# Expert stage of a mixture-of-experts and attention kernel: down product in plain fp32 with standing weights, attention weights split later

## The chip, the cores and the metric

The kernel runs on one core of one Trainium2 chip. The metric is the device time of one execution in microseconds (us), the median of several. A profile of one execution gives the duration of each instruction, who waited for whom, and the traffic of the DMA engines. Engines: TensorE (PE; its weight loads are PEld), VectorE (DVE), ScalarE (ACT), GpSimd (POOL), SyncE (SP, which here only issues DMAs; SPq in the rows).

## What is computed

x has 8 batches of 512 tokens of 512 numbers, all fp32 (4096 tokens).

```python
xn  = layernorm(x)
s   = attention(xn, Wqkv, out_w)            # 16 heads of 32
# routing: sigmoid scores, 3 of 8 groups, 4 of 32 experts per token, weights sum to 2.5
# every expert takes at most C = 160 tokens, in order
Xp  = xn[slots_token].reshape(32, 160, 512)
G   = einsum('ecd,edi->eci', Xp, W_gate)    # d = 512, i = 256
U   = einsum('ecd,edi->eci', Xp, W_up)
Y   = einsum('eci,eid->ecd', silu(G) * U, W_down)
moe = scatter_add(slots_token, Y * slots_w) + shared_expert(xn)
out = x + s * silu(moe)
```

## The kernel before

It has three stages, one after the other: tokens_phase, experts_phase, attention_phase. Each is a block in which every engine has its own program, written out by hand, and semaphores tie them together. An engine works its program strictly in order, and so does SP: a DMA that stands behind a wait in SP's program is issued after that wait.

The tokens stage goes over the 8 batches: layernorm, routing, the shared expert. fp32 products are made there from three products of fp32r parts (high x high, low x high, high x low): ACT copies a tile to fp32r (the high part) and DVE subtracts that copy from the tile (the low part). Beside this the tokens stage splits the attention weights, 0.5 MB per batch: wb_raw is loaded by SP (L236 to L239), split by ACT (L374) and DVE (L576), and stored to wb_hi and wb_lo in HBM by SP (L245, L246).

The expert stage goes over 32 experts. Per expert, SP loads 1 MB of gate and up weights (load_gu, L769 and L770, into one of two raw_gu buffers) and 0.5 MB of down weights (load_dn, L775, into one of two raw_dn buffers). POOL gathers the 160 token rows into one of three xs buffers (L797) and adds the results to acc_rows by an indirect DMA (L807). On TensorE, loop e runs gate_up(e+1), turn(e+2), down(e):

- turn (L898): 8 transposes bring the gathered rows into tpe, and ACT's x_copy (L830) copies them to xt.
- gate_up (L910): 16 plain fp32 matmuls, each with 128x128 weights from raw_gu standing and 160 columns of xt moving, into one of two gup buffers in PSUM. Then ACT's silu (L835) and DVE's hidden (L876).
- down (L923): 12 fp32r matmuls with he_hi or he_lo standing and 512 columns of dn_hi or dn_lo moving. The split needs ACT's split_dn (L826), DVE's dn_part (L869), ACT's hid_high (L839) and DVE's he_lo (L878). The result yp has tokens on partitions, so ACT scales it by each token's share into ys (L862).

load_gu(e) waits for gate_up(e-2), load_dn(e) for the split of expert e-2. SP's loop also loads what the attention stage needs first (load_next, L784 and L1625): w_hi after expert 3, w_lo in four parts in loops 26 to 29, xT_hi and xT_lo of batch 0 (1 MB each) in loops 28 and 29, and the biases in loop 30.

The attention stage starts when the last scatter and these loads have landed.

Of the kernel before, what the change touches and what calls it, by code (L numbers as in the profile page):

```python
# [13 lines left out]
P = 128  # L14
# [30 lines left out]
def tokens_phase(nc, consts, x, router_wT, e_bias, gateT, upT, downT, qkvT, outT,  # L45
                 xn_rows, acc_rows, table, wb_hi, wb_lo, xT):
# [4 lines left out]
    with ExitStack() as ctx:  # L51
# [27 lines left out]
        wb_raw = sb("wb_raw", [P, 1024])  # L79
        wb_h = sb("wb_h", [P, 1024], F32R)  # L80
        wb_l = sb("wb_l", [P, 1024], F32R)
# [73 lines left out]
        wb_loaded = sem("a_wb_loaded")  # L155
        wb_high = sem("a_wb_high")
        wb_split = sem("a_wb_split")
        pool_set = sem("a_pool_set")
        carried = sem("a_carried")
        wb_stored = sem("a_wb_stored")  # L160
# [46 lines left out]
        def _(sp):  # L207
# [20 lines left out]
            def batch(n, i, u):  # L228
# [4 lines left out]

                sp.wait_ge(wb_stored, 32 * n)
                if u == 0:
                    sp.dma_start(wb_raw[:], qkvT[bass.ts(i, P), 0:1024]).then_inc(wb_loaded, 32)  # L236
                else:
                    sp.dma_start(wb_raw[:, 0:512], qkvT[bass.ts(i, P), 1024:1536]).then_inc(wb_loaded, 16)
                    sp.dma_start(wb_raw[:, 512:1024], outT[bass.ts(i, P), :]).then_inc(wb_loaded, 16)  # L239
# [4 lines left out]
                sp.wait_ge(wb_split, n + 1)  # L244
                sp.dma_start(wb_hi[bass.ts(i, P), u * 1024:(u + 1) * 1024], wb_h[:].bitcast(F32)).then_inc(wb_stored, 16)  # L245
                sp.dma_start(wb_lo[bass.ts(i, P), u * 1024:(u + 1) * 1024], wb_l[:].bitcast(F32)).then_inc(wb_stored, 16)  # L246
# [11 lines left out]
            sp.wait_ge(wb_stored, 32 * B)  # L258
# [55 lines left out]
        def _(act):  # L314
# [40 lines left out]
            def batch(n, i, u):  # L355
# [17 lines left out]
                act.wait_ge(wb_loaded, 32 * n + 32)  # L373
                act.activation(wb_h[:], wb_raw[:], ACT.Copy).then_inc(wb_high, 1)  # L374
# [25 lines left out]
        def _(dve):  # L400
# [155 lines left out]
            def batch(n, i, u):  # L556
# [18 lines left out]
                dve.wait_ge(wb_high, n + 1)  # L575
                dve.tensor_tensor(wb_l[:], wb_raw[:], wb_h[:].bitcast(F32), ALU.subtract).then_inc(wb_split, 1)  # L576
# [127 lines left out]
def experts_phase(nc, consts, W_gate, W_up, W_down, xn_rows, acc_rows, table, load_next, wait_next):  # L704
    ident, = consts
    C2 = 2 * CAP
    NX = 3

    with ExitStack() as ctx:  # L709
# [14 lines left out]
        dn_hi = [sb(f"dn_hi{i}", [P, IT, D], F32R) for i in range(2)]  # L724
        dn_lo = [sb(f"dn_lo{i}", [P, IT, D], F32R) for i in range(2)]
# [3 lines left out]
        hid_e = sb("hid_e", [P, IT, CAP])  # L729
        he_hi = [sb(f"he_hi{i}", [P, IT, CAP], F32R) for i in range(2)]  # L730
        he_lo = [sb(f"he_lo{i}", [P, IT, CAP], F32R) for i in range(2)]
        ys = [sb(f"ys{i}", [HALF, 2, D]) for i in range(2)]

        gup = [pb(f"gup{i}", [P, IT, 512]) for i in range(2)]
        tpe = pb("tpe", [P, 2, 512])
        yp = pb("yp", [P, 2, D])
# [9 lines left out]
        dn_high = sem("e_dn_high")  # L746
        dn_low = sem("e_dn_low")
# [5 lines left out]
        hhi_done = sem("e_hhi_done")  # L753
        hlo_done = sem("e_hlo_done")
        down_done = sem("e_down_done")
        y_done = sem("e_y_done")
# [8 lines left out]
        def _(sp):  # L765
# [6 lines left out]
            def load_dn(e):  # L772
                if e >= 2:
                    sp.wait_ge(dn_low, e - 1)
                sp.dma_start(raw_dn[e % 2][:], down_v[e]).then_inc(dn_loaded[e % 2], 16)  # L775
# [5 lines left out]
            for e in range(2, E):  # L781
                load_gu(e)
                load_dn(e)
                part = {3: 0, E - 6: 1, E - 5: 2, E - 4: 3, E - 3: 4, E - 2: 5}.get(e)  # L784
                if part is not None:
                    load_next(sp, part)
# [34 lines left out]
        def _(act):  # L821
            def split_dn(e):
                if e >= 2:
                    act.wait_ge(down_done, 2 * (e - 1))
                act.wait_ge(dn_loaded[e % 2], 16 * (e // 2 + 1))
                act.activation(dn_hi[e % 2][:], raw_dn[e % 2][:], ACT.Copy).then_inc(dn_high, 1)  # L826

            def x_copy(e):
                act.wait_ge(tr_done, e + 1)
                act.activation(xt[e % 2][:].rearrange("p (a b) s -> p a (b s)", b=2), tpe[:, :, 0:C2], ACT.Copy  # L830
                               ).then_inc(x_copied, 1)

            def silu(e):
                act.wait_ge(gu_done, e + 1)
                act.activation(silu_e[:], gup[e % 2][:, :, 0:CAP], ACT.Silu).then_inc(silu_done, 1)  # L835

            def hid_high(e):
                act.wait_ge(hid_done, e + 1)
                act.activation(he_hi[e % 2][:], hid_e[:], ACT.Copy).then_inc(hhi_done, 1)  # L839
# [6 lines left out]
            split_dn(0)  # L846
            x_copy(1)
            silu(0)
            hid_high(0)
            for e in range(E):  # L850
                if e + 1 < E:
                    split_dn(e + 1)
                    silu(e + 1)
                if e + 2 < E:
                    x_copy(e + 2)
                if e + 1 < E:
                    hid_high(e + 1)
                if e >= 2:
                    act.wait_ge(scattered[e % 2], 32 * (e // 2))
                for h in range(2):  # L860
                    act.wait_ge(down_done, 2 * e + h + 1)
                    act.activation(ys[e % 2][:, h, :], yp[0:HALF, h, :], ACT.Copy, scale=shares[:, h, e:e + 1]  # L862
                                   ).then_inc(y_done, 1)

        @block.vector
        def _(dve):
            def dn_part(e):
                dve.wait_ge(dn_high, e + 1)
                dve.tensor_tensor(dn_lo[e % 2][:], raw_dn[e % 2][:], dn_hi[e % 2][:].bitcast(F32), ALU.subtract  # L869
                                  ).then_inc(dn_low, 1)  # L870

            def hidden(e):
                dve.wait_ge(silu_done, e + 1)
                if e > 0:
                    dve.wait_ge(hlo_done, e)
                dve.tensor_tensor(hid_e[:], silu_e[:], gup[e % 2][:, :, CAP:C2], ALU.mult).then_inc(hid_done, 1)  # L876
                dve.wait_ge(hhi_done, e + 1)
                dve.tensor_tensor(he_lo[e % 2][:], hid_e[:], he_hi[e % 2][:].bitcast(F32), ALU.subtract  # L878
                                  ).then_inc(hlo_done, 1)

            dve.wait_ge(slots_turned, 1)
            dve.tensor_copy(tokens[:], tpe[0:HALF, 0, 0:2 * E].rearrange("p (h e) -> p h e", h=2)).then_inc(tokens_done, 1)
            dn_part(0)
            hidden(0)
            for e in range(1, E):
                dn_part(e)
                hidden(e)

        @block.tensor
        def _(pe):  # L890
# [10 lines left out]
            def gate_up(e):  # L901
                pe.wait_ge(gu_loaded[e % 2], 32 * (e // 2 + 1))
                pe.wait_ge(x_copied, e + 1)
                if e >= 2:
                    pe.wait_ge(hid_done, e - 1)
                for it in range(IT):
                    at = slice(it, I, IT)
                    for j in range(2):
                        for k in range(KT):
                            last = pe.matmul(gup[e % 2][:, it, j * CAP:(j + 1) * CAP], raw_gu[e % 2][:, j, k, at],  # L910
# [3 lines left out]
            def down(e):  # L914
                pe.wait_ge(hlo_done, e + 1)
                pe.wait_ge(dn_low, e + 1)
                if e > 0:
                    pe.wait_ge(y_done, 2 * e)
                for h in range(2):
                    at = slice(h * HALF, (h + 1) * HALF)  # L920
                    for it in range(IT):
                        for q, (hp, w) in enumerate(((he_hi, dn_hi), (he_lo, dn_hi), (he_hi, dn_lo))):
                            last = pe.matmul(yp[0:HALF, h, :], hp[e % 2][:, it, at], w[e % 2][:, it, :],  # L923
                                             start=(it == 0 and q == 0), stop=(it == IT - 1 and q == 2))
                    last.then_inc(down_done, 1)
# [13 lines left out]
            for e in range(E):  # L939
                if e + 1 < E:  # L940
                    gate_up(e + 1)
                if e + 2 < E:
                    turn(e + 2)
                down(e)

# [651 lines left out]
def recurrent_moe_attention_kernel(nc: bass.Bass, x: bass.AP, qkv_wT: bass.AP, qkv_b: bass.AP, out_wT: bass.AP,  # L1597
# [9 lines left out]
    wb_hi = scratch("wb_hi", [D, 4 * D])  # L1607
    wb_lo = scratch("wb_lo", [D, 4 * D])
    xT = scratch("xT", [B, 2, P, KT * S])

    with ExitStack() as ctx:
        ident = ctx.enter_context(nc.sbuf_tensor("ident", [P, P], F32))
        tokens_phase(nc, (ident,), x, router_wT, e_bias, gateT, upT, downT, qkv_wT, out_wT,
                     xn_rows, acc_rows, table, wb_hi, wb_lo, xT)
# [7 lines left out]
        o_bias = ctx.enter_context(nc.sbuf_tensor("o_bias", [P, D], F32))  # L1622
        next_loaded = ctx.enter_context(nc.semaphore("next_loaded"))

        def load_next(sp, part):  # L1625

            def weights(tile, rows, k):
                sp.dma_start(tile[:, k, :].bitcast(F32), rows[k * P:(k + 1) * P, :]).then_inc(next_loaded, 16)

            if part == 0:  # L1630
                for k in range(KT):
                    weights(w_hi, wb_hi, k)
            elif part <= KT:
                weights(w_lo, wb_lo, part - 1)
            if part in (KT - 1, KT):
                tile = (xT_hi, xT_lo)[part - KT + 1]
                sp.dma_start(tile[:].bitcast(F32), xT[0, part - KT + 1].rearrange("p (k s) -> p k s", k=KT)
# [50 lines left out]
```

## Time and profile before

| | us |
|---|---|
| median of 3 runs | 1636.05 (1633.42 to 1636.79) |
| the profiled execution, its own time | 1632.09 |
| its span, first to last instruction | 1630.4 |
| TensorE busy in the span | 1471.1 (90%) |
| VectorE busy | 1026.1 (63%) |
| ScalarE busy | 938.1 (58%) |
| GpSimd busy | 980.1 (60%) |

Matmuls are pipelined: the busy time of one is longer than the distance from its start to the next one's start. For the cost of a series one takes the distance between starts. "x32" is the number of instructions of a merged row; an fp32 matmul is two instructions. A bracket at a row's end is the idle time of that engine before it, with what ended it.

### The profile page before, as it was taken

How to read it: one execution, taken by the hardware profiler on the slowest of the kernel's cores; microseconds unless marked ns; L12 is line 12 of the kernel's file. 1: busy time of each engine (PE TensorE's matmuls, PEld its weight loads, DVE VectorE, ACT ScalarE, POOL GpSimd, SP SyncE). 2: the span in 40 equal slices, each digit the busy share in tenths (PEclk: the TensorE clock that was granted, in tenths of full speed). 3: DMA queues.
4: the chain of work that ended last, by engine and by line, in shares of the span. 5: the costliest groups of instructions: out<-in, count | busy, mean ns of one | idle time of the engine just before them, and what ended most of it. 6: DMA issues, size and time to landing. Idle time of an engine off the chain costs nothing.

```text
span 1630.4 us, 23509 instructions
## 1 busy us (share of the span) xinstructions
PE 1471.1 (90%) x7572; PEld 1180.4 (72%) x7572; DVE 1026.1 (63%) x1682; ACT 938.1 (58%) x1281; POOL 980.1 (60%) x589
## 2 busy tenths in 40 slices
PE   4999999958999998488999999999999999999984
PEld 3788888847878877365877777777777777777753
DVE  6777777502222222158878788778788787887782
ACT  2444444313444444147877777777777777777773
POOL 1444444453555554247768777677687687776783
PEclk9999999979999999789999999999999999999987
DMA  8466665349989998325534625445455446254342
GB/s 292 132 216 219 221 219 189 142 137 309 262 246 247 258 312 261 55 49 120 118 73 108 159 56 152 103 93 152 81 127 130 77 113 158 51 150 109 77 130 65
DMA packets 109791, 251.40 MB, mean 154 GB/s; under 512 B 19968, under 2 KB 21024, under 8 KB 104352
## 3 DMA queue, kind: packets, MB, share of 16 engines
q1 hardware_dynamic: 90800, 220.11, 45.4%
q0 software_dynamic: 18928, 30.48, 9.8%
q8 instruction: 36, 0.59, 0.2%
q14 instruction: 27, 0.22, 0.0%
HBM read 129.37 MB, written 70.36 MB: 123 GB/s over the span
## 4 chain that ended last, share of the span: by engine, by line
PE 35%; DVE 8%; DMA 6%; issue 5%; ACT 3%; SPq 2%; POOL 1%; DVEq 0%; POOLq 0%; ACTq 0%
PE pv L1523 8%; PE aux L1473 7%; PE mx L1501 6%; PE sc L1512 5%; PE aux L1536 4%; PE aux L1483 4%; DMA k_stack<-k_lo 3%; DVE neg_max L1324 3%; ACT probs L1209 2%; DVE p_hi L1331 2%; SPq L1112 1%; DMA q_stack<-q_hi 1%; DVE ctx_sum L1337 1%; POOL p_lo L1439 1%; DVE norm L1343 1%
## 5 line engine op out<-in xcount | busy, mean ns | idle before, releaser
L1439 POOL TENSOR_TENSOR p_lo<-probs,p_hi 128x1024 fp32r<-128x1024 f32 x256 | 622.0, 2433 | 257.7 <-DVE p_hi L1331 178.2
L1324 DVE TENSOR_REDUCE neg_max<-mx 128x2 f32<-128x1024 f32 x256 | 311.2, 1216 | 36.5 <-PE mx L1501 35.7
L1209 ACT ACTIVATE probs<-sc 128x1024 f32<-128x1024 f32 x256 | 261.7, 1022 | 112.4 <-PE sc L1512 108.4
L1523 PE MATMUL pv<-p_hi,v_cols 128*96 128x512 f32 x512 | 205.4, 401 | 7.4 <-POOL p_lo L1439 7.3
L1523 PE MATMUL pv<-p_lo,v_cols 128*96 128x512 f32 x512 | 203.7, 398 | 0.0
L1501 PE MATMUL mx<-k_stack,q_stack 96*128 96x512 f32 x512 | 168.7, 412 | 38.6 <-DVE neg_max L1324 19.9
L1331 DVE CAST p_hi<-probs 128x1024 fp32r<-128x1024 f32 x144 | 131.1, 910 | 93.6 <-ACT probs L1209 86.4
L1512 PE MATMUL sc<-q_stack,k_stack 98*128 98x512 f32 x512 | 168.4, 410 | 10.6 <-ACT probs L1209 8.0
L807 POOL DMA_INDIRECT acc_rows<-ys,tokens x64 | 91.3, 1426 | 130.7 <-ACT ys L862 112.9
L305 POOL DMA_INDIRECT slot_table<-entry,slot_no x128 | 131.4, 1027 | 43.7 <-issue 43.7
L1501 PEld LDWEIGHTS mx<-k_stack,q_stack 96*128 96x128 f32 x512 | 95.2, 194 | 82.3 <-DVE neg_max L1324 32.3
L910 PEld LDWEIGHTS gup<-xt,raw_gu 128*128 128x128 f32 x1024 | 144.9, 199 | 8.3 <-DMA raw_gu<-in_W_up_dram 2.8
L910 PE MATMUL gup<-xt,raw_gu 128*128 128x160 f32 x1024 | 147.0, 303 | 3.6 <-ACT xt L830 1.8
L1215 ACT ACTIVATE p_hi<-probs 128x1024 fp32r<-128x1024 f32 x112 | 118.7, 1060 | 5.3 <-PE pv L1523 1.8
L1523 PEld LDWEIGHTS pv<-p_hi,v_cols 128*96 128x96 f32 x512 | 84.0, 164 | 43.5 <-POOL p_lo L1439 14.7
L1473 PE MATMUL aux<-xT_hi,w_hi 128*128 128x512 f32 x256 | 103.2, 403 | 13.4 <-PEq L709 12.7
L1523 PEld LDWEIGHTS pv<-p_lo,v_cols 128*96 128x96 f32 x512 | 84.4, 165 | 35.4 <-issue 0.3
L1512 PEld LDWEIGHTS sc<-q_stack,k_stack 98*128 98x128 f32 x512 | 86.6, 194 | 30.4 <-ACT probs L1209 12.3
L869 DVE TENSOR_TENSOR dn_lo<-raw_dn,dn_hi 128x1024 fp32r<-128x1024 f32 x32 | 39.3, 1228 | 109.0 <-ACT dn_hi L826 109.0
L653 PE MATMUL gu<-xT_hi,sw_hi 128*128 128x512 f32 x256 | 103.3, 403 | 0.0
L1473 PE MATMUL aux<-xT_lo,w_hi 128*128 128x512 f32 x256 | 102.5, 400 | 0.0
L1473 PE MATMUL aux<-xT_hi,w_lo 128*128 128x512 f32 x256 | 101.7, 397 | 0.0
(179 smaller groups left out, 3191.8 us busy)
## 6 DMA issues: line engine op xcount, KB each, us to landing
raw_gu<-in_W_gate_dram SPq DMA_DIRECT2D x32, 512.0 KB, 4.7
raw_gu<-in_W_up_dram SPq DMA_DIRECT2D x32, 512.0 KB, 6.2
raw_dn<-in_W_down_dram SPq DMA_DIRECT2D x32, 512.0 KB, 8.3
q_stack<-q_hi SPq DMA_DIRECT2D x128, 128.0 KB, 3.4
k_stack<-k_hi SPq DMA_DIRECT2D x128, 128.0 KB, 4.1
xT_hi<-xT SPq DMA_DIRECT2D x9, 1024.0 KB, 4.9
xT_lo<-xT SPq DMA_DIRECT2D x9, 1024.0 KB, 8.6
xin<-in_x_dram SPq DMA_DIRECT2D x8, 1024.0 KB, 7.7
```

The lines of the kernel that those rows point to most:

```text
L305: pool.indirect_dma_start(out=table, out_offset=bass.IndirectOffsetOnAxis(ap=slot_no[:, j:j + 1], axis=0), in_=entry[:, t, k, :], in_offse ...
L653: last = pe.matmul(gu[mt % 2][:, j, :], w[:, k, at:at + P], xt[:, k, :], start=(k == 0 and q == 0), stop=(k == KT - 1 and q == 2))
L910: last = pe.matmul(gup[e % 2][:, it, j * CAP:(j + 1) * CAP], raw_gu[e % 2][:, j, k, at], xt[e % 2][:, k, :], start=(k == 0), stop=(k == KT ...
L1209: act.activation(probs[pair][:], sc[:], ACT.Exp, scale=SCALE).then_inc(exp_done, 1)
L1215: act.activation(p_hi[pair][:], probs[pair][:], ACT.Copy).then_inc(phi_done[pair], 1)
L1324: dve.tensor_reduce(neg_max[h // 2][:, h % 2, 2 * tp:2 * tp + 2], mx[:], AX.X, ALU.max, negate=True).then_inc(mx_read, 1)
L1331: dve.tensor_copy(p_hi[pair][:], probs[pair][:]).then_inc(phi_done[pair], 1)
L1439: pool.tensor_tensor(p_lo[pair][:], probs[pair][:], p_hi[pair][:].bitcast(F32), ALU.subtract).then_inc(plo_done, 1)
L1473: last = pe.matmul(aux[bank][:], w[:, k, cols], xt[:, k, :], start=(k == 0 and q == 0), stop=(k == KT - 1 and q == 2))
L1501: last = pe.matmul(mx[:, n, :], stack[0][g2][0:K3, h, at], stack[1][g2][0:K3, h, :], start=True, stop=True)
L1512: last = pe.matmul(sc[:, n, :], stack[1][g2][:, h, at], stack[0][g2][:, h, :], start=True, stop=True)
L1523: last = pe.matmul(pv[h % 2][0:VW, :], v_cols[c // 2][:, 2 * pair + n, (c % 2) * 2 + h // 2, first:first + 3, :] .rearrange("p b d -> p (b ...
```

## The change

In the expert stage the down product is made in plain fp32: 8 matmuls with 128x128 weights from raw_dn standing and 160 columns of hid_e moving, into ytp, which has the output features on partitions. DVE copies ytp to yt (y_copy), 8 transposes on TensorE (turn_back) bring it back to tokens on partitions in yp, and ACT scales it into ys (share). The four splitting steps go. gup has one buffer instead of two, xs four instead of three, hid_e two. TensorE's loop e runs gate_up(e+1), turn_back(e-1), turn(e+2), down(e). load_dn(e) waits for down(e-2).

The attention weights are no longer split in the tokens stage. SP loads them raw in loops 8 to 15 of the expert stage, 0.5 MB per loop into one of two w_raw buffers, and ACT (split_high) and DVE (split_low) split them in loops 9 to 16 straight into w_hi and w_lo. xT_hi, xT_lo and the biases are loaded in loops 16, 17 and 18. The core of the diff, with the lines of the tokens stage and the declarations left out:

```diff
-    NX = 3
+    W_FROM = 8
+    NX = 4
...
             def load_dn(e):
                 if e >= 2:
-                    sp.wait_ge(dn_low, e - 1)
+                    sp.wait_ge(down_done, e - 1)
                 sp.dma_start(raw_dn[e % 2][:], down_v[e]).then_inc(dn_loaded[e % 2], 16)
...
             for e in range(2, E):
                 load_gu(e)
                 load_dn(e)
-                part = {3: 0, E - 6: 1, E - 5: 2, E - 4: 3, E - 3: 4, E - 2: 5}.get(e)
-                if part is not None:
-                    load_next(sp, part)
+                load_next(sp, e - W_FROM)
...
+            x_copy(1)
+            silu(0)
+            for e in range(E):
+                if e + 2 < E:
+                    x_copy(e + 2)
+                if e > 0:
+                    share(e - 1)
+                if e + 1 < E:
+                    silu(e + 1)
+                split_high(act, e - W_FROM - 1)
+            share(E - 1)
...
+            def hidden(e):
+                dve.wait_ge(silu_done, e + 1)
+                if e >= 2:
+                    dve.wait_ge(down_done, e - 1)
+                dve.tensor_tensor(hid_e[e % 2][:], silu_e[:], gup[:, :, CAP:C2], ALU.mult).then_inc(hid_done, 1)
+
+            def y_copy(e):
+                dve.wait_ge(down_done, e + 1)
+                if e > 0:
+                    dve.wait_ge(back_done, e)
+                dve.tensor_copy(yt[:].rearrange("p (a b) s -> p a (b s)", b=2), ytp[:, :, 0:C2]).then_inc(yt_copied, 1)
...
+            hidden(0)
             for e in range(E):
                 if e + 1 < E:
+                    hidden(e + 1)
+                y_copy(e)
+                split_low(dve, e - W_FROM - 1)
...
             def gate_up(e):
                 pe.wait_ge(gu_loaded[e % 2], 32 * (e // 2 + 1))
                 pe.wait_ge(x_copied, e + 1)
-                if e >= 2:
-                    pe.wait_ge(hid_done, e - 1)
+                if e > 0:
+                    pe.wait_ge(hid_done, e)
...
             def down(e):
+                pe.wait_ge(dn_loaded[e % 2], 16 * (e // 2 + 1))
+                pe.wait_ge(hid_done, e + 1)
+                if e > 0:
+                    pe.wait_ge(yt_copied, e)
+                for n in range(KT):
+                    at = (n % 2) * CAP
+                    for it in range(IT):
+                        last = pe.matmul(ytp[:, n // 2, at:at + CAP], raw_dn[e % 2][:, it, n * P:(n + 1) * P],
+                                         hid_e[e % 2][:, it, :], start=(it == 0), stop=(it == IT - 1))
+                last.then_inc(down_done, 1)
+
+            def turn_back(e):
+                pe.wait_ge(yt_copied, e + 1)
                 if e > 0:
                     pe.wait_ge(y_done, 2 * e)
                 for h in range(2):
+                    for n in range(KT):
+                        last = pe.transpose(yp[0:HALF, h, n * P:(n + 1) * P], yt[:, n, h * HALF:(h + 1) * HALF], ident[:])
+                last.then_inc(back_done, 1)
...
             for e in range(E):
                 if e + 1 < E:
                     gate_up(e + 1)
+                if e > 0:
+                    turn_back(e - 1)
                 if e + 2 < E:
                     turn(e + 2)
                 down(e)
+            turn_back(E - 1)
...
+        def load_next(sp, n):
+
+            if 0 <= n < 2 * KT:
+                k, u = divmod(n, 2)
+                if n >= 2:
+                    sp.wait_ge(w_low, n - 1)
+                rows = slice(k * P, (k + 1) * P)
+                if u == 0:
+                    sp.dma_start(w_raw[0][:], qkv_wT[rows, 0:2 * D]).then_inc(w_loaded[0], 32)
+                else:
+                    sp.dma_start(w_raw[1][:, 0:D], qkv_wT[rows, 2 * D:3 * D]).then_inc(w_loaded[1], 16)
+                    sp.dma_start(w_raw[1][:, D:2 * D], out_wT[rows, :]).then_inc(w_loaded[1], 16)
+            if n in (2 * KT, 2 * KT + 1):
+                tile = (xT_hi, xT_lo)[n - 2 * KT]
...
+        def split_low(dve, n):
+            if 0 <= n < 2 * KT:
+                k, u = divmod(n, 2)
+                part = slice(u * 2 * D, (u + 1) * 2 * D)
+                dve.wait_ge(w_high, n + 1)
+                dve.tensor_tensor(w_lo[:, k, part], w_raw[u][:], w_hi[:, k, part].bitcast(F32), ALU.subtract
+                                  ).then_inc(w_low, 1)
```

## Rows read from the trace of the kernel before

**Rows 1.** Stretches: length, busy (instructions) PE, PEld, DVE, ACT, POOL, clock, DMA, GB/s.

```profile
80.00:120.00 40.00, 39.95 (x197) 32.30 (x196) 28.44 (x86) 16.41 (x22) 17.34 (x17) 1.00 0.61 212
376.26:641.92 265.66, 244.11 (x1509) 209.17 (x1508) 64.21 (x87) 110.78 (x174) 139.21 (x114) 0.97 0.95 280
```

**Rows 2.** Timeline of one undisturbed expert: start, us, engine, line, operation, tiles, [idle before].

```profile
376.26 4.51 PE L910 MATMUL gup<-xt,raw_gu 128*128 128x160 f32 x32
...
380.61 1.07 PE L898 MATMUL tpe<-ident,xs 80*128 80x80 f32 x8
...
380.81 0.44 ACT L835 ACTIVATE silu_e<-gup 128x320 f32<-128x320 f32 x1 [2.71 <-PE gup L910]
...
381.28 0.49 DVE L876 TENSOR_TENSOR hid_e<-silu_e,gup 128x320 f32<-128x320 f32 x1 [1.93 <-ACT silu_e L835]
...
381.48 0.44 PE L923 MATMUL yp<-dn_hi,he_hi 128*80 128x512 f32 x1
...
381.72 0.70 ACT L830 ACTIVATE xt<-tpe 128x640 f32<-128x640 f32 x1 [0.47 <-PE tpe L898]
...
383.11 0.68 ACT L862 ACTIVATE ys<-yp,shares 80x512 f32<-80x512 f32 x1 [0.33 <-PE yp L923]
...
384.28 4.51 PE L910 MATMUL gup<-xt,raw_gu 128*128 128x160 f32 x32
```

**Rows 3.** Waits of the expert stage: who, for whom, us in total, times, longest.

```profile
PE tpe L898 <- DMA xs<-xn_rows,tokens: 29.1, 20, 9.3
```

**Rows 4.** SP's own waits, same stage and columns.

```profile
SPq L769 <- PE gup L910: 223.9, 29, 17.3
```

**Rows 5.** Weight loads: count, KB, median us to landing; L775 with issue ns and landing min/median/max.

```profile
raw_gu<-in_W_gate_dram SPq DMA_DIRECT2D x32, 512.0 KB, 4.7
raw_gu<-in_W_up_dram SPq DMA_DIRECT2D x32, 512.0 KB, 6.2
...
L775 SPq DMA_DIRECT2D raw_dn<-in_W_down_dram x32: 425/447/919, 346.8 to 635.7; - x32
...
DMA to landing us min/median/max: 5.3/8.3/19.1
```

**Rows 6.** Timeline and stretches around two idle times of TensorE.

```profile
392.51 1.34 PE L898 MATMUL tpe<-ident,xs 80*128 80x80 f32 x8 [3.72 <-DMA xs<-xn_rows,tokens]
...
393.00:395.00 2.00, 2.00 (x11) 1.48 (x10) 0.02 (x1) 1.06 (x2) 0.00 (x0) 0.50 1.06 305
...
397.00:399.00 2.00, 1.74 (x5) 0.75 (x3) 0.00 (x0) 0.42 (x2) 0.00 (x0) 0.67 1.01 324
...
556.06 1.19 PE L898 MATMUL tpe<-ident,xs 80*128 80x80 f32 x8 [1.42 <-DMA xs<-xn_rows,tokens]
...
555.00:561.00 6.00, 4.94 (x29) 4.00 (x30) 0.98 (x2) 2.81 (x6) 2.10 (x3) 1.00 0.94 282
```

**Rows 7.** Timeline of TensorE in the tokens stage, eight transposes and what follows.

```profile
196.29 1.03 PE L605 MATMUL tp<-ident,xn 128*128 128x128 f32 x8
197.16 0.21 PE L626 MATMUL lgpx<-chosen,before 128*128 128x32 bf16 x2
```

**Rows 8.** DVE's split of the down weights: duration ns min/median/max.

```profile
L869 DVE TENSOR_TENSOR dn_lo<-raw_dn,dn_hi x32: 1224/1226/1296, 360.3 to 645.3; 128x1024 fp32r<-128x1024 f32 x32
```

**Rows 9.** Timeline of SP's issues around the bias loads.

```profile
618.23 5.62 SPq L1641 DMA_DIRECT2D qk_bias<-in_qkv_b_dram  x2
...
633.55 0.43 SPq L769 DMA_DIRECT2D raw_gu<-in_W_gate_dram  x1
```

**Rows 10.** Timeline of TensorE in the first batch.

```profile
63.38 0.47 PE L681 MATMUL tp<-sw_hi,hid_hi 128*128 128x512 f32 x1 [2.22 <-DVE hid_lo L566]
```

**Rows 11.** Timeline at the end of the expert stage.

```profile
641.92 4.51 PE L910 MATMUL gup<-xt,raw_gu 128*128 128x160 f32 x32
...
653.10 0.68 ACT L862 ACTIVATE ys<-yp,shares 80x512 f32<-80x512 f32 x1 [0.65 <-PE yp L923]
```

## What is predicted

> **What bounds the kernel now.** I read the busy times by stretch first, then one undisturbed expert in the timeline, then the waits, SP's own waits, and the landing times of the DMAs. The kernel has three stages. In the tokens stage TensorE is busy all the time once the first batch is through [rows 1]: what leaves ACT, DVE or the queues there is worth nothing except where TensorE still waits. The attention stage is not edited. So the change is decided in the expert stage, from about 357 us to 666 us, and there mainly in the 29 expert periods between the start of the third gate_up at 376.26 and of the last at 641.92 [rows 2, 11]: 265.66 us, 9.16 us each.
>
> An undisturbed period is 8.02 us [rows 2]: gate_up from 376.26 to 380.61 (4.35), turn to 381.48 (0.87), the old down to 384.28 (2.80). TensorE does nothing but work in it. The other 1.14 us of the mean are mostly 29.1 us of waits of turn for gathered rows [rows 3], while the DMA engines are 95% busy [rows 1]. So the stage before is TensorE's own time plus late gathers on crowded DMA engines.
>
> What matters next is SP. It is one queue in program order, and it waits in that order: 223.9 us in 29 waits, all for gate_up to free raw_gu [rows 4]. Whatever stands ahead of load_gu in that queue delays weights that TensorE needs.
>
> **The change, part by part.** *TensorE's work.* gate_up is 32 instructions (two per fp32 matmul, 160 columns) in 4.35 us, 0.136 us each. The new down is 8 fp32 matmuls of the same shape, 16 instructions, 2.18 us, against 2.80 before. turn_back adds 8 transposes of 128x128 output columns; eight 128x128 fp32 transposes of the tokens stage take 0.87 us from the first to the next operation [rows 7]. Fewer weight columns (80) can't make it dearer than that by these rows. Period by TensorE alone: 4.35 + 0.87 + 0.87 + 2.18 = 8.27 us, 0.25 more than before.
>
> *A new wait in every period.* gup has one buffer now, so gate_up(e+2) waits for hidden(e+1), and that waits for silu(e+1). ACT's new order puts silu(e+1) behind x_copy(e+2) and share(e-1), and x_copy(e+2) waits for turn(e+2), late in the period. From the start of turn: 1.11 us until the copy begins, copy 0.70, two shares of 0.68, silu 0.44, hand-over 0.03, hidden 0.49 [rows 2], and 0.03 again to TensorE: 4.16 us. TensorE has only 0.87 + 2.18 = 3.05 us of work for that time, so it idles 1.11 us per period and the period is 4.35 + 0.87 + 4.16 = 9.38 us. An idle of 1.42 us, at 556.06, left the clock at full speed [rows 6], so I add nothing for the clock here. ACT's and DVE's splits of the down weights (1.2 us each per expert on DVE) go, but they were beside TensorE's work and are worth nothing by themselves. Against 9.16 us: 29 x 9.38 = 272.0, **+6.4 us**. In this I let the gather waits vanish: there are four xs buffers, and the gathers get more than a period between issue and turn; if they stay late, up to 29.1 us come back (C below).
>
> *Moved loads: later weights.* load_dn(e) waits for down(e-2) instead of the early split, and load_gu(e+1) stands behind it on SP, so down, gate and up weights are now issued together after down. up is then third in line. Before, gate lands 4.7 us after its issue, up 6.2, dn 8.3, issued some 0.45 us apart [rows 5]; the third in line lands 9.2 us after the first issue at the median (0.9 + 8.3), 6.2 at the minimum. It is needed 1.11 + 9.38 = 10.5 us after down. The median is hidden with 1.3 us to spare; the slow ones (up to 19.1) are not, and the two w_raw loads without a wait and the two 1 MB xT loads lengthen the line by 0.5 to 1 MB. I take **+8 us** in all (0 to 25).
>
> *The wait that decides.* load_next(n) with n = e-8 stands in SP's queue between load_dn(e) and load_gu(e+1). From n = 2 on it waits for split_low(n-2), to reuse w_raw. split_low(e-10) is DVE's last step of loop e-1, behind hidden(e) and y_copy(e-1), thus behind down(e-1). But gate_up(e+1) is TensorE's very next step after down(e-1). So for e = 10 to 15 the gate and up weights of the next expert are only **issued** after TensorE has run out of work, six times, for gate_up(11) to gate_up(16). The double buffer of raw_gu is of no use there. Queued behind SP's wait: w_raw's own load, gate, up, and dn; TensorE waits for gate and up, and ACT, DVE and POOL for TensorE.
>
> The price of one: from turn's start hidden ends at 4.13; y_copy (128x640; dn_lo's 1.226 us for 1024 columns [rows 8] by columns gives 0.77, and ACT's copy of the same shape is 0.70) ends at 4.9, split_low, the shape of dn_lo, at 6.2. Then SP issues w_raw (0.5 MB), gate, up: up is third in line again, 6.2 to 9.2 us. I take 7.7, the middle: the queue is empty of older loads, but the scatters and gathers of that expert run then. gate_up starts at 13.9 instead of 4.16: 9.7 us late. TensorE idles about 10.8 us, and comes back at the lower of its two clock levels: after an idle of 3.72 us it restarted at 392.51 with a granted clock of 0.50 (1.2 GHz), and was at 0.67 in the mean of 397 to 399, thus back at 2.4 GHz at 398.3 [rows 6]: 5.8 us at half speed, 2.9 us lost. Together 12.6 us, six times: **+76 us**. With both ends of the landing time: 11.1 to 14.1 each, 67 to 85.
>
> The Trainium skill (page "DMA: Bandwidth & Descriptors", section "Anatomy of one DMA") gives a DMA, there one of GpSimd's queue, 2.0 us plus its bytes at 436 GB/s. By that 1.5 MB would land in about 5.6 us (an estimate), and the six stalls would cost some 13 us less; no load of this trace that stood third in line was that quick [rows 5], so the rows decide.
>
> *Biases.* The small bias loads move from SP's last loop to e = 18. There they held SP from 618.23 to 633.55, 15.3 us [rows 9], with large loads queued ahead. If they do it again, the gate weights of expert 19 are issued 15.3 us after down(16) and land 6.7 us later, 22 against 10.5 needed: 11 us, plus the clock. If the hold was the backlog ahead (four 1 MB loads in the two loops before it then, two now), it costs nothing. I take **+6** (0 to 14).
>
> *End of the stage.* Before, the last share ends at 653.78, 11.86 us after the last gate_up starts [rows 11]. After: gate_up 4.35, turn_back and down(30) to 7.4, meanwhile share(29), silu and hidden to 7.8, y_copy(30) 8.6, turn_back 9.4, down(31) 11.6, y_copy 12.6 with its hand-over, turn_back 13.5, two shares 15.1. **+3.3 us**; the scatters behind it stay.
>
> *Tokens stage.* Removed are, per batch, one ACT copy, one DVE subtraction (1.23 us, the shape of rows 8) and the wb loads and stores from SP's queue. TensorE is full from the second batch on [rows 1], so this counts once: in batch 0 TensorE waits 2.22 us for DVE [rows 10], and DVE comes 1.2 us sooner. **-1.2 us** (0 to -2.2). Nobody waits for what stands behind the wb DMAs on SP.
>
> **Sum**, against the profiled execution's own 1632.1 us (span 1630.4): -1.2 + 6.4 + 8 + 76 + 6 + 3.3 = +98.5, thus 1730.6. That execution is 4 us under the median of the runs (1636.05), so I forecast **1735 us**.
>
> **Rivals.** *A, faster:* TensorE's own time is all that counts. If ACT's chain and SP's wait both hide, that is, if weights land before TensorE needs them though issued late, the period is 8.27 us and the gather waits are gone: 29 x 8.27 = 239.8, 26 us less, about 1612. The 95% DMA share and SP's program order speak against it. *B, the queue's wait costs little:* the chain of 9.38 us holds but each stall is half as dear, because loads on an idle queue land fast and the clock stays up: 6 x 6 = 36 instead of 76, no bias hold, 1650 to 1690. For it: gate alone landed in 3.2 to 4.7 us. Against: two more loads stand in the line, and 10 us of idle are far more than the 3.72 that brought the clock down. *C, the line is always late:* the third place in SP's line costs 1 to 2 us in every period beside the stalls, or the gathers stay late, and the bias hold is whole; decisive once landing passes 10.5 us; 1735 + 35 to 65, thus 1770 to 1800. *D, SP isn't held,* that is, the edit doesn't delay load_gu as I read it; then 1655 at most.
>
> **How the numbers follow.** Forecast with its bounds: stalls 67 to 85; elsewhere 7.5 (6.4 + 3.3 - 2.2) to 48.7 (6.4 + 25 + 14 + 3.3); so 1711 to 1770 on the level of the median: 0.76. A: 0.05. B: 0.08. C: 0.07. D: 0.04, half of it within 0.2%, about what a measurement of this kernel tells from no change. The range is 1695 to 1775: it takes in a stall some 2.6 us cheaper than its lower bound, between the forecast and B, and the cheap end of C, and leaves out A, B and D. Faster 0.05, same 0.02, slower 0.93.
>
> **What would show it.** In the profile after: TensorE's gate_up waits for raw_gu about 10 us six times in a row, near a third of the expert stage, with a clock of 0.50 behind each; SP waits for DVE's split before w_raw; the other periods are 9.4 us with TensorE waiting about 1 us for hidden; gather waits nearly gone; DMA share low in the stalled part. If the gate_up starts of experts 11 to 16 are 9 to 10 us apart instead of 20 to 23, I am wrong. If all periods are 11 us, C holds.

## The result and the profile after

The changed kernel takes 1732.92 us (median of 4 runs, 1730.88 to 1734.47) against 1634.85 us before: ratio 1.0583, 95% interval 1.0555 to 1.0611. It is 98 us slower. The profiled execution took 1731.69 us, with a span of 1730.0.

First the starts of gate_up in the timeline of TensorE after (the answer to [rows 2]); the bracket is TensorE's idle time before the row and what ended it. They are gate_up of experts 9, 10, 11, 12, 16, 17 and 18, and two of the quiet part.

```profile
438.29 4.59 PE L877 MATMUL gup<-xt,raw_gu 128*128 128x160 f32 x32 [0.66 <-DVE hid_e L839]
450.57 6.05 PE L877 MATMUL gup<-xt,raw_gu 128*128 128x160 f32 x32 [3.67 <-DMA raw_gu<-in_W_up_dram]
473.46 6.54 PE L877 MATMUL gup<-xt,raw_gu 128*128 128x160 f32 x32 [12.82 <-DMA raw_gu<-in_W_up_dram]
496.80 6.81 PE L877 MATMUL gup<-xt,raw_gu 128*128 128x160 f32 x32 [12.77 <-DMA raw_gu<-in_W_up_dram]
...
592.79 6.61 PE L877 MATMUL gup<-xt,raw_gu 128*128 128x160 f32 x32 [13.87 <-DMA raw_gu<-in_W_up_dram]
604.08 4.59 PE L877 MATMUL gup<-xt,raw_gu 128*128 128x160 f32 x32 [0.66 <-DVE hid_e L839]
616.89 6.29 PE L877 MATMUL gup<-xt,raw_gu 128*128 128x160 f32 x32 [4.22 <-DMA raw_gu<-in_W_up_dram]
...
655.67 4.59 PE L877 MATMUL gup<-xt,raw_gu 128*128 128x160 f32 x32 [0.66 <-DVE hid_e L839]
664.94 4.59 PE L877 MATMUL gup<-xt,raw_gu 128*128 128x160 f32 x32 [0.66 <-DVE hid_e L839]
```

A quiet period is 9.27 us (655.67 to 664.94), with TensorE waiting for hidden in each. From 450.57 to 604.08 seven periods take 153.5 us instead of 64.9: six waits for raw_gu of 12.4 to 13.9 us, for gate_up(11) to gate_up(16), and a slower gate_up behind each (6.5 to 7.2 us instead of 4.59). Two smaller waits stand beside them, 3.67 us for expert 10 and 4.22 us for expert 18.

The waits of the expert stage after (waiter, for whom, us in total, times, longest; the answer to [rows 3, 4], the SP rows from SP's own list) name the chain:

```profile
PE gup L877 <- DMA raw_gu<-in_W_up_dram: 85.8, 8, 13.9
PE gup L877 <- DVE hid_e L839: 15.6, 22, 1.7
...
PE tpe L865 <- DMA xs<-xn_rows,tokens: 9.6, 1, 9.6
...
SPq L750 <- PE ytp L889: 202.0, 24, 17.6
SPq L1616 <- DVE w_lo L1642: 65.4, 3, 22.1
SPq L1614 <- DVE w_lo L1642: 58.3, 3, 21.2
```

SP stood 123.7 us in six waits for DVE's split (L1642) ahead of a w_raw load (L1614, L1616). Only one wait for gathered rows is left, the one at the start of the stage. One stall in the timeline of all engines, from turn on:

```profile
457.33 1.10 PE L865 MATMUL tpe<-ident,xs 80*128 80x80 f32 x8
458.26 2.38 PE L889 MATMUL ytp<-hid_e,raw_dn 128*128 128x160 f32 x16
...
460.20 0.43 ACT L806 ACTIVATE silu_e<-gup 128x320 f32<-128x320 f32 x1
...
460.67 0.49 DVE L839 TENSOR_TENSOR hid_e<-silu_e,gup 128x320 f32<-128x320 f32 x1 [12.53 <-ACT silu_e L806]
461.07 0.82 DVE L845 COPY yt<-ytp 128x640 f32<-128x640 f32 x1
...
461.81 1.22 DVE L1642 TENSOR_TENSOR w_lo<-w_raw,w_hi 128x1024 fp32r<-128x1024 f32 x1
...
463.05 0.36 SPq L1614 DMA_DIRECT2D w_raw<-in_qkv_wT_dram  x1
463.45 0.48 SPq L744 DMA_DIRECT2D raw_gu<-in_W_gate_dram  x1
463.98 0.43 SPq L745 DMA_DIRECT2D raw_gu<-in_W_up_dram  x1
...
473.46 0.90 PE L877 MATMUL gup<-xt,raw_gu 128*128 128x160 f32 x2 [12.82 <-DMA raw_gu<-in_W_up_dram]
```

down ends, hidden, y_copy and split_low follow on DVE, SP moves 0.02 us after split_low, and the gate and up weights that TensorE needs next are issued only now. up is in 10.4 us later. The stretches show the clock and the DMA engines (length, busy PE, PEld, DVE, ACT, POOL, clock, DMA share, GB/s): a quiet period, the first stalled period, the wait in it, what follows that wait, and the seven periods together.

```profile
382.69:391.95 9.26, 8.60 (x64) 8.37 (x65) 1.22 (x3) 2.17 (x4) 4.93 (x5) 1.00 0.86 242
450.57:473.46 22.89, 10.07 (x64) 9.81 (x64) 2.35 (x3) 3.12 (x5) 6.92 (x7) 0.72 0.58 144
463.00:474.00 11.00, 0.54 (x2) 0.54 (x3) 0.02 (x1) 0.00 (x0) 3.37 (x3) 0.53 0.93 249
474.00:486.00 12.00, 10.03 (x64) 9.77 (x62) 1.95 (x3) 3.12 (x5) 1.40 (x1) 0.86 0.01 2
...
450.57:604.08 153.51, 74.96 (x449) 73.18 (x449) 14.77 (x20) 21.56 (x35) 31.33 (x28) 0.72 0.44 126
```

The DMA engines are full while TensorE waits (0.93) and empty while it works (0.01): load and work take turns, where a double buffer should let them run side by side. TensorE comes back at 1.2 GHz (0.53 in the wait's stretch, 0.86 in the mean of the next 12 us).

The balance of the two traces, by starts of gate_up and of the attention stage: tokens stage 3.3 us less (gate_up(0) at 356.11 instead of 359.44), the first two gate_ups 0.6 more, the 29 periods 365.6 instead of 265.7 (+99.9), the end of the stage 27.9 instead of 23.8 (+4.1), attention 963.0 instead of 964.7 (-1.6): +99.6, the difference of the spans.

### The profile page after: what moved, and what is told of

Its sections match the earlier page's. It is cut to its first block, busy times and chain, and to the rows that moved or that the text cites. A ratio compares the mean times of both kernels' runs of the same rounds, so it can differ in the third digit from the quotient of the medians.

```text
span 1730.0 us, 24213 instructions
## 1 busy us (share of the span) xinstructions
PE 1490.5 (86%) x7956; PEld 1229.7 (71%) x7956; DVE 993.0 (57%) x1650; ACT 885.6 (51%) x1217; POOL 972.4 (56%) x589
## 4 chain that ended last, share of the span: by engine, by line
PE 33%; DVE 8%; DMA 5%; issue 5%; ACT 3%; SPq 1%; POOL 1%; DVEq 0%; POOLq 0%; ACTq 0%
PE pv L1501 8%; PE aux L1451 7%; PE mx L1479 5%; PE sc L1490 5%; PE aux L1514 4%; PE aux L1461 4%; DMA k_stack<-k_lo 3%; DVE neg_max L1302 3%; ACT probs L1187 2%; DVE p_hi L1309 2%; DMA q_stack<-q_hi 1%; SPq L1090 1%; DVE ctx_sum L1315 1%; POOL p_lo L1417 1%; DMA gate<-acc_rows 1%
## 5 line engine op out<-in xcount | busy, mean ns | idle before, releaser
L877 PE MATMUL gup<-xt,raw_gu 128*128 128x160 f32 x1024 | 165.9, 326 | 102.4 <-DMA raw_gu<-in_W_up_dram 85.8
L877 PEld LDWEIGHTS gup<-xt,raw_gu 128*128 128x128 f32 x1024 | 159.1, 216 | 109.1 <-DMA raw_gu<-in_W_up_dram 88.6
L839 DVE TENSOR_TENSOR hid_e<-silu_e,gup 128x320 f32<-128x320 f32 x32 | 15.6, 488 | 354.8 <-ACT silu_e L806 347.2
L799 ACT ACTIVATE xt<-tpe 128x640 f32<-128x640 f32 x32 | 22.5, 704 | 320.2 <-PE tpe L865 320.2
L287 POOL DMA_INDIRECT slot_table<-entry,slot_no x128 | 127.6, 997 | 43.4 <-issue 43.4
```

Of the source, the lines that this page charges most:

```text
L287: pool.indirect_dma_start(out=table, out_offset=bass.IndirectOffsetOnAxis(ap=slot_no[:, j:j + 1], axis=0), in_=entry[:, t, k, :], in_offse ...
L877: last = pe.matmul(gup[:, it, j * CAP:(j + 1) * CAP], raw_gu[e % 2][:, j, k, at], xt[e % 2][:, k, :], start=(k == 0), stop=(k == KT - 1))
```

## The experiments

Attention's own length varied from 961 to 971 us between the profiles, though its code is the same; so beside the time I give the start of attention in the profile (665.7 before, 767.0 after), which leaves the attention stage out.

**e1: eight w_raw buffers.** SP's wait goes because nothing has to be reused.

```diff
-        w_raw = [... for i in range(2)]
+        w_raw = [... for i in range(2 * KT)]
...
-                if n >= 2:
-                    sp.wait_ge(w_low, n - 1)
```

> The changed kernel with eight w_raw buffers instead of two: SP has nothing to wait for before a w_raw load. Order of the loads, bytes and all work stay. If SP's wait ahead of load_gu is the cause, the six waits of gate_up for raw_gu of 12.4 to 13.9 us go. What may stay is the longer line (gate_up(10) was 3.0 us late with one w_raw load ahead and no wait): 0 to 3 us in each of six periods, so 1732.9 - 88.6 + 0 to 18 = 1644 to 1663 us. If the cause were the 0.5 MB more on the DMA engines per loop, the stalls stay above 10 us each: 1715 or more. If TensorE's added work is the cause, nothing changes: 1733.

Measured: 1647.59 us (1645.71 to 1656.05), ratio to before 1.0085 (1.0054 to 1.0117), attention at 687.7 in the profiled execution, which took 1654.94 us. The six long waits are gone; six of 0.85 to 3.63 us are left, the line's own length:

```profile
PE gup L877 <- DMA raw_gu<-in_W_up_dram: 14.4, 6, 3.6
```

Same bytes, same order: the wait in SP's queue alone was worth 85 us by the medians and 79 us by the start of attention. Neither the 0.5 MB more per loop nor TensorE's added work is the cause of the long waits.

**e2: the same wait, one loop later.**

```diff
-                load_next(sp, e - W_FROM)
+                load_next(sp, e - W_FROM - 1)
```

> The changed kernel with SP's load_next one loop later (load_next(e - W_FROM - 1)); splits, buffers and the wait stay. SP then waits for a split that ends in the same loop as down(e-2), which load_dn(e) has just waited for: 2 to 3 us instead of a whole period. Theory (it is where the wait stands, not that there is one): each stall falls from 14.4 to about 3 to 6 us (2 to 3 us held, and one more 0.5 MB load in the line of 9.9 us against 10.4 needed), six or eight times: 1732.9 - 88.6 + 18 to 45 = 1662 to 1690 us. If any wait of SP on the split costs the same, the time stays at 1733.

Measured: 1660.76 us, ratio 1.0155 (1.0124 to 1.0187), attention at 693.4. SP's own waits in e2:

```profile
SPq L1616 <- DVE w_lo L1642: 6.1, 3, 2.0
SPq L1614 <- DVE w_lo L1642: 6.1, 3, 2.0
```

Six waits again, for the same splits, but 12.2 us instead of 123.7. It is where the wait stands in the order of the loops that costs, not that there is one. One line recovers 72 us.

**e5: the weights ahead of the load that waited.**

```diff
                 load_gu(e)
+                load_next(sp, e - W_FROM - 1, False)
                 load_dn(e)
-                load_next(sp, e - W_FROM)
+                load_next(sp, e - W_FROM, True)
...
+            if ahead:
+                if 2 <= n < 2 * KT:
+                    sp.wait_ge(w_low, n - 1)
+                return
...
-                if n >= 2:
-                    sp.wait_ge(w_low, n - 1)
```

> The changed kernel with SP's wait where it is, but the gate and up weights issued ahead of the w_raw load that waited. Splits the price of a stall: if the place of up as third in the line counts, up lands one 0.5 MB load sooner, about 2.4 us (10.3 us third, 7.0 for gate as second), six times 2.4 = 14 us less: about 1718 us. If the line is limited by the gathers and scatters beside it, no gain: 1733.

Measured: 1707.46 us in one run, attention at 739.3. The six waits are 9.1 to 10.6 us instead of 12.4 to 13.9, some 2.7 us each (16 us); the rest of the 25 us are the waits of experts 10 and 18, which went too, as the loads are one loop later. The place in the line has a price, but three quarters of a stall stay.

**e3: silu first on ACT.**

```diff
+                if e + 1 < E:
+                    silu(e + 1)
                 if e + 2 < E:
                     x_copy(e + 2)
                 if e > 0:
                     share(e - 1)
-                if e + 1 < E:
-                    silu(e + 1)
```

> The changed kernel with ACT's order silu(e+1), x_copy(e+2), share(e-1) instead of x_copy, share, silu. gate_up then no longer waits for hidden: it idled 0.66 us (1.0 us from down's last start) in 22 periods of 9.27 us. By TensorE's work the period falls to 8.27 us. Theory: stalls of 14.4 us remain, the other 22 periods lose 0.6 to 1.0 us each if the weights land in time: 1733 - 13 to 22 = 1711 to 1720 us. Rival: the line of loads (9.9 us for the third) now ends last, 8.3 + little slack instead of 10.4 us, and takes the wait's place: 1725 to 1735.

Measured: 1721.12 us in one run, attention at 753.5. The wait for hidden is gone but for one, and 12 us came back. The waits for raw_gu became 16 instead of 8:

```profile
PE gup L877 <- DMA raw_gu<-in_W_up_dram: 88.1, 16, 12.8
PE gup L877 <- DVE hid_e L839: 1.7, 1, 1.7
```

Both expectations are half right: where the line of loads is in time, the period is 8.4 us; where it isn't, it takes the wait's place.

**e4: both (eight buffers, silu first).** The edits of e1 and e3.

> Eight w_raw buffers and ACT's order with silu first: neither SP's wait nor gate_up's wait for hidden is left. If the two add up, the 25 or so periods of 9.27 us fall towards TensorE's own 8.3 to 8.5 us: 1647.6 - 15 to 20 = 1628 to 1633 us. Rival: with shorter periods the third load in the line (9 to 10 us) ends after TensorE in most periods, and little is left of the gain: 1640 to 1648.

Measured: 1644.46 us (1636.90 to 1648.43), ratio 1.0058 (1.0021 to 1.0094), attention at 669.5. By the medians little is left of the gain, as the rival had it: 3 us against e1, within the spread of either. The profiles say otherwise. The 29 periods take 268.4 us in e4 and 286.8 in e1, 18 us less, as the first expectation had it, though gate_up now waits 16 times for up, 17.2 us in all. The profiled execution of e1 was 7 us above its median, and the attention stage of e4's, 971 us, was the longest of all; so which of the two holds stays open.

**e9: as e4, gate and up issued ahead of down.**

```diff
+            load_gu(2)
             for e in range(2, E):
-                load_gu(e)
+                if e + 1 < E:
+                    load_gu(e + 1)
                 load_dn(e)
```

> As e4 (new down product, eight w_raw buffers, silu first), with SP issuing load_gu(e+1) ahead of load_dn(e), thus right after gate_up(e-1) instead of after down(e-2). Theory: what was left in e4 are 16 waits of gate_up for up as the third load in the line (17.2 us, plus the lower clock behind some). With 3 to 4 us more to spare they go, and the period is TensorE's own 8.4 us: 1644.5 - 17 to 25 = 1620 to 1628 us; still above the e8 kernel, whose own period is 8.02. Rival: the DMA engines are full and only the place of the wait changes: 1638 to 1645.

Measured: 1612.49 us, ratio 0.9851 (0.9835 to 0.9868), attention at 645.5: faster than expected, by 32 us against e4 in the medians and 24 us in the start of attention. No wait of gate_up for raw_gu is left (two waits for gathered rows are, 1.4 us in all), with the DMA engines at 0.99 over the periods:

```profile
373.00:620.00 247.00, 245.64 (x1875) 244.65 (x1874) 47.94 (x67) 73.81 (x124) 135.52 (x111) 1.00 0.99 285
```

So the line in e4 was late because it was issued late, not because the engines could carry no more. With these waits out, the new down product has the period that TensorE's work gives it, 8.4 us. e9 beats the kernel before by 1.5%, but with the fourth xs buffer and the moved split in it; e6, e8 and e10 below show what those give with the old down product.

**e7: the down product alone.** The new expert stage, its fourth xs buffer included, with the attention weights split and loaded as before.

```diff
-                split_high(act, e - W_FROM - 1)
...
-                load_next(sp, e - W_FROM)
+                part = {3: 0, E - 6: 1, E - 5: 2, E - 4: 3, E - 3: 4, E - 2: 5}.get(e)
+                if part is not None:
+                    load_next(sp, part)
```

> The changed expert stage with the attention weights split in the tokens stage and loaded as before (w_hi after expert 3, w_lo, xT and biases in the last loops): the down product's part of the change alone. No wait of SP on a split. Theory: periods of 9.27 us against 9.16, about 2 us more at the end, and the old large loads now stand ahead of gate and up weights in a line with less to spare: 4 MB once (about 10 us late), 1 to 2 MB in four loops (2 to 5 us each), biases: 1650 to 1680 us, slower than before. If the plain fp32 down product is a gain that only the stalls hid, it is below 1630.

Measured: 1669.81 us, ratio 1.0206 (1.0153 to 1.0259), attention at 701.2. The periods are 9.27 us here too. w_hi's 4 MB stand ahead of gate and up once, in a queue with little to spare:

```profile
407.63 6.14 PE L899 MATMUL gup<-xt,raw_gu 128*128 128x160 f32 x32 [14.22 <-DMA raw_gu<-in_W_up_dram]
```

The last five periods lose another 14 us, with waits for up of 2.8 to 5.2 us behind w_lo and xT.

**e6: the kernel before with four xs buffers.**

```diff
-    NX = 3
+    NX = 4
```

> The kernel before with four xs buffers instead of three, nothing else. In the changed kernel the waits of turn for gathered rows went from 20 times to the first one. If the fourth buffer did that, the 20 us of waits beyond the first go here too: 1615 to 1625 us. If it was the longer period and the lower DMA share (0.79 instead of 0.95), the waits stay or move to the weights: 1630 to 1636.

Measured: 1618.99 us, ratio 0.9898 (0.9866 to 0.9930), attention at 650.9. The 19 waits for gathered rows after the first are gone and nearly all periods are 8.02 us, at a DMA share of 0.98:

```profile
PE gup L910 <- DMA raw_gu<-in_W_up_dram: 14.5, 3, 7.3
PE tpe L898 <- DMA xs<-xn_rows,tokens: 10.0, 1, 10.0
```

The fourth buffer, not an emptier DMA, ended the waits for rows. A part moved to the weights: gate_up waits 14.5 us for up, nearly all of it for experts 4 and 29, behind the large loads of the attention weights, where the kernel before waited 1.8 us. One number beats the kernel before by 1%.

**e8 and e10: the other part alone, with the split down product of before.** e8 has the kernel before's expert stage with four xs buffers, and the attention weights loaded raw into eight buffers; e10 spreads those loads over every second loop.

```diff
-                load_next(sp, e - W_FROM)
+                load_next(sp, at_loop(e))
...
+    def at_loop(e):
+        return (e - 4) // 2 if e % 2 == 0 else -1
...
```

The splits on ACT and DVE move with the loads.

> The other part alone: the split down product of before, with the attention weights loaded raw into eight buffers in the expert stage, and four xs buffers. gate and up weights are issued right after gate_up, with 11.7 us to spare instead of 10.4, TensorE's own period is 8.02 us. If the gathers come in time and the tokens stage keeps its 3 us: 1605 to 1620 us, faster than both kernels. If the loads crowd the gathers as before: 1625 to 1635.

> As e8 (split down product of before, eight w_raw buffers, four xs), with the attention weights loaded in every second loop from 4 to 18 instead of eight loops in a row, xT and biases in loops 20, 22 and 24. In e8 two waits for raw_gu (4.3 us, and some 2 us of lower clock) stood near the end of the eight loops, where the 1 MB xT loads follow. Theory: spread out, the line recovers between two loads: 1604.7 - 4 to 7 = 1598 to 1601 us, the fastest of all. If it is xT alone that causes them, they stay: 1604.

Measured: e8 1604.70 us, ratio 0.9814 (0.9768 to 0.9860), attention at 636.6; e10 1597.66 us, ratio 0.9754 (0.9737 to 0.9770), attention at 629.2. e10 is the fastest: its waits for raw_gu are one of 0.3 us.

```profile
PE gup L892 <- DMA raw_gu<-in_W_up_dram: 0.3, 1, 0.3
```

Loading the weights raw is a gain once SP has nothing to wait for: e8 takes 14 us less than e6, which differs in splitting them in the tokens stage and loading the halves. The old down product stays ahead of the new by its period, 8.02 us in e10 against 8.37 in e9; the pieces of TensorE's work had given 8.27 for the new one.

## Why the prediction came out, and where it was off

The forecast was 1735 us (1695 to 1775); 1732.92 was measured. The step that carried it, SP held behind a split at the end of the period, six times, for gate_up(11) to (16), is what the trace shows (22.9 to 25.1 us apart, where 20 to 23 were named), and e1 and e2 show that it is the cause. The terms of the sum:

| term | predicted | measured in the trace after |
|---|---|---|
| six stalls | +76 (67 to 85) | +87.1 |
| periods (9.38 us each) | +6.4 | +3.1 (9.27 us) |
| late loads | +8 (0 to 25) | +9.7 |
| biases | +6 (0 to 14) | 0 |
| end of the stage | +3.3 | +4.1 |
| tokens stage | -1.2 (0 to -2.2) | -3.3 |

The measured terms add to 100.7 us, where the forecast had 98.5; the first two gate_ups (+0.6) and the attention stage (-1.6) bring them to the 99.6 between the spans. The mechanism held, but that the total came within 2 us is in part luck: stalls 11 us too small stand against biases, periods and a tokens stage that were 6, 3 and 2 us too dear.

**Six stalls, too small and outside its own bounds.** The step that failed is the landing time, 7.7 us between 6.2 and 9.2 from the line's first issue. In the six stalls gate_up starts 10 to 11.5 us after that issue, 10.4 in the first; SP itself moved 5.7 us after turn's start there, where 6.2 was named. The landing of up from its own issue, about 1 us behind the line's first, 440 to 605 us, after (ns of issue, then us to landing, min/median/max):

```profile
L745 SPq DMA_DIRECT2D raw_gu<-in_W_up_dram x9: 432/432/615, 439.6 to 604.8; - x9
...
DMA to landing us min/median/max: 9.0/9.9/13.6
```

I had the queue empty of older loads and took the middle; yet even in the quiet periods (382 to 440 us) the median of up was 7.8 us from its own issue, 8.6 from the line's first. In the stall POOL issues its scatters and gathers at the very time at which SP moves (461.2 to 467.0), so that they share the engines with the line; that this is the reason was not tried. The clock's part was the other way: about 2.2 us per stall (gate_up 6.5 to 7.2 us instead of 4.59) where I took 2.9 from one restart. By the price of the Trainium skill (page "DMA: Bandwidth & Descriptors", section "Anatomy of one DMA") the three loads would have landed in 5.6 us, an estimate. The quickest third load in the traces before and after landed about 6.2 us after its line's first issue, and the measurement decides.

**Periods.** The wait for hidden is there, but a little shorter: the two shares overlap on ACT (1.25 us for both, where I took 2 x 0.68), and the period is 9.27 us. That the gather waits vanish was right, and e6 shows that the fourth buffer is enough for that, without the longer period.

**Late loads** came out near in size, as two waits: expert 10, behind the second w_raw load (3.0 us and 1.5 us of clock), and expert 18, behind xT (3.5 and 1.7). I had named the loads, but taken the 8 us and not worked them out, so the match is luck.

**Biases.** The step that failed is the hold of SP. After:

```profile
613.08 0.99 SPq L1624 DMA_DIRECT2D qk_bias<-in_qkv_b_dram  x2
...
615.21 0.45 SPq L744 DMA_DIRECT2D raw_gu<-in_W_gate_dram  x1
```

2.1 us instead of the 15.3 of [rows 9], so the term is nothing. But the reason that I gave for this case, two 1 MB loads ahead instead of four, is not borne out: e7 has the four ahead, as the kernel before, and SP is held 2.1 us; e8 has two, and it is held 13.3 us (e7, then e8).

```profile
660.15 0.98 SPq L1641 DMA_DIRECT2D qk_bias<-in_qkv_b_dram  x2
...
662.28 0.43 SPq L766 DMA_DIRECT2D raw_gu<-in_W_gate_dram  x1
...
491.71 3.86 SPq L1623 DMA_DIRECT2D qk_bias<-in_qkv_b_dram  x2
...
505.00 0.47 SPq L748 DMA_DIRECT2D raw_gu<-in_W_gate_dram  x1
```

The hold goes with how new the weight loads just ahead are. Where the biases are issued less than 5 us after up, SP is held longer: 15.3 us in the kernel before, 17.7 in e6, 13.3 in e8, 9.4 in e10, 7.3 in e9 and 5.3 in e5. In the kernel after, e1 to e4 and e7, load_dn first waits for down, the biases are issued 7 to 14 us after up, and SP is held 2.1 to 2.6 us. No run moves the bias loads alone, so this is argued from the order.

**End of the stage.** The last share ends 15.9 us after the last gate_up starts, where 15.1 was named: it waited for the scatter that frees its ys buffer (3.6 us of ACT's idle time), which the sum left out.

**Tokens stage**, outside its bounds. The idle of [rows 10] fell from 2.22 to 0.81 us, as the 1.2 us of DVE's step says. What I left out is what that idle did: before, the granted clock was 0.72 in the mean of 62 to 68 us behind it, after it is 1.00 in 60 to 66. So a shorter idle saved its length and the clock.

**Rival A** (1612 us if both waits hide) was not this kernel, but its number was that of e9, 1612.49, where both are taken out. That is luck to the last digits, as the period is 8.37 us there and not 8.27.

## What to carry to other kernels

An in-order DMA queue is part of the critical path: for each wait in it, ask in which loop its releaser runs, and what the engine that ends the path needs from the loads behind it; here the same wait cost 124 us of SP's time in one loop and 12 us in the next. Before a period is priced by the work of its engines, write down how long each load has between its issue and its use: moving gate and up ahead of the load that waits for down was worth 24 us up to the start of attention (e4 to e9). A parameter that is changed on the way, like a buffer count, is worth a run by itself: the fourth xs buffer alone gave 18 us (e6).

## What the runs showed of the hardware beyond that

A DMA share of 0.99 is no sign of a bound: e9 has it, with 285 GB/s over the periods and no wait for weights, and e10 moved 300 GB/s over its periods with one wait of 0.3 us. Issuing the small bias loads held SP 5.3 to 17.7 us where up had been issued less than 5 us before, and 2.1 to 2.6 us where it had been issued 7 us before or earlier. An idle of TensorE of 0.66 us in every period left the granted clock at 1.00; one of 2.22 us did not.
